# A first step's upper maxima split on VectorE, the last piece's end in two halves, and a new order within the steps

## The edit

VectorE makes the three parts of the first step's upper maxima, which GpSimd made before; GpSimd keeps all others. The last piece (512 tokens) goes through its end in two halves of 256 tokens, `tail`, in six PSUM banks that are free by then; the piece before it keeps its code, placed between them by `LEFT_FINISH`. The key blocks are taken in another order, and the places of the events are new numbers; in `BETWEEN` and `FIRST`, left out here, some 35 of the first step's events move, among them `fill rows 1` from 30 to 29, `weights` from 25 to 18, `spread` from 11 to 15 and `counts` from 36 to 44. ScalarE's `scale` waits for `xt_copied` and moves from place 65 to 7.

```diff
-KEY_ORDER = (0, 3, 6, 7, 4, 5, 1, 2)
+KEY_ORDER = (2, 1, 7, 5, 0, 4, 6, 3)
...
-PV_AT = ((10, 15, 17, 19, 19, 22, 30, 33, 37, 42, 42, 42), (7, 10, 17, 17, 24, 24, 30, 30, 37, 40, 42, 43))
+PV_AT = ((10, 14, 19, 19, 20, 27, 30, 33, 37, 42, 42, 42), (8, 12, 18, 18, 22, 28, 30, 33, 37, 41, 44, 44))
...
-LEFT_FINISH = [('read ot', 1), ('divide', 1), ('store', 0), ('times', 1), ('store', 1), ('read y', 0), ('fill y', 0), ('add', 0), ('read y', 1), ('fill ot', 1), ('fill y', 1), ('add', 1)]
+LEFT_FINISH = [('copy', 0), ('scale', 0), ('copy', 1), ('turn', 0), ('turn', 1), ('add part', 0), ('divide', 0), ('times', 0), ('add part', 1), ('divide', 1), ('times', 1), ('fill y', None), ('fill ot', 0), ('fill ot', 1), ('read ot', 0), ('read ot', 1), ('read y', None), ('add', None), ('store', None), ('fill y', 0), ('fill y', 1), ('gate', 0), ('sum', 0), ('gate', 1), ('sum', 1), ('store', 0), ('store', 1)]
...
     for step, what, *of in ORDER[0]:
-        if step == -1:
+        if step == -1 and what == "PV":
             yield what, PAIRS - 1, 1, of
...
+            def tail(stage, part):
...
+                elif stage == "divide":
+                    dve.wait_ge(S["tail_added"], part + 1)
+                    dve.wait_ge(S["o_done"], LASTP)
+                    dve.reciprocal(rden[:, mine, :], num[:, kept:kept + PB // 2, :, HE]).then_inc(S["tail_inverted"], 1)
...
+                elif stage == "gate":
+                    dve.wait_ge(S["tail_y_full"], part + 1)
+                    dve.wait_ge(S["gate_done"], PIECES)
+                    dve.wait_ge(S["y3_done"], LASTP)
+                    dve.tensor_tensor(y1[:, mine, :], tail_bank("y", part).rearrange("p (n d) -> p n d", n=PB // 2),
+                                      gate[:, kept:kept + PB // 2, :], ALU.mult).then_inc(S["tail_gated"], 1)
...
                 elif what == "MAX":
                     maxima(of[0], 2 * u + par)
+                    if (of[0], u, par) == (1, 0, 0):
+                        max_parts(dve, 1, 0)
...
-                elif what == "PARTS":
-                    max_parts(of[0], 2 * u + par)
+                elif what == "PARTS" and (of[0], u, par) != (1, 0, 0):
+                    max_parts(pool, of[0], 2 * u + par)
```

More of the change, by code:

```diff
@@ L143 @@
 SBANKS, STBANKS = 3, 3
-PV_AT = ((10, 15, 17, 19, 19, 22, 30, 33, 37, 42, 42, 42), (7, 10, 17, 17, 24, 24, 30, 30, 37, 40, 42, 43))
-SU_AT = (1, 1, 2, 3, 4, 5, 6, 7, 8, 8, 10, 11, 11, 12, 14, 14, 15, 16, 17, 18, 19, 20, 22, 23, 25, 26, 26, 27, 27, 29, 30, 31, 32, 33, 34, 34, 35, 38, 38)
+PV_AT = ((10, 14, 19, 19, 20, 27, 30, 33, 37, 42, 42, 42), (8, 12, 18, 18, 22, 28, 30, 33, 37, 41, 44, 44))
+SU_AT = (1, 1, 2, 3, 4, 5, 6, 7, 7, 8, 9, 11, 11, 12, 13, 13, 14, 16, 17, 18, 20, 20, 21, 21, 23, 24, 25, 26, 28, 29, 29, 31, 32, 33, 34, 35, 35, 38, 38)
 assert all(at > units[-1] for ats in PV_AT for at, units in zip(ats, PV_UNITS))
@@ L219 @@
 LAST_FINISH = {35: ['divide', 'times'], 36: ['fill ot'], 37: ['read ot']}
-LEFT_FINISH = [('read ot', 1), ('divide', 1), ('store', 0), ('times', 1), ('store', 1), ('read y', 0), ('fill y', 0), ('add', 0), ('read y', 1), ('fill ot', 1), ('fill y', 1), ('add', 1)]
-PREPARE = {'norm': 0, 'fill xt': 5, 'read xt': 4, 'scan': 13, 'fill q': 12, 'read q': 12, 'mid q': 15, 'low q': 18, 'fill k': 15, 'read k': 19, 'mid k': 23, 'low k': 23, 'split': 24, 'scale': 65, 'fill v': 41, 'read v': 40, 'fill suf': 54, 'read suf': 54}
@@ L226 @@
-FFN = {'halve': 16, 'near': 29, 'far': 41, 'fill ffn': 59, 'read ffn': 58, 'tanh': 61, 'gate': 61, 'shift': 62}
-FINISH = {'divide': 28, 'times': 51, 'fill ot': 65, 'read ot': 65, 'fill y': 68, 'read y': 68, 'add': 68, 'store': 62}
-AT = ({'max 0': 3, 'fill out 0': 7, 'read out 0': 7, 'fill rows 0': 10, 'read rows 0': 10, 'v': 14, 'fill rows 1': 32, 'read rows 1': 32, 'fill out 1': 24, 'read out 1': 33, 'weight 0': 13, 'weight 1': 28, 'parts 0': 7, 'parts 1': 25, 'load 1': 5, 'load 0': 34}, {'max 0': 5, 'fill out 0': 5, 'read out 0': 5, 'fill rows 0': 8, 'read rows 0': 10, 'v': 15, 'fill rows 1': 32, 'read rows 1': 32, 'fill out 1': 32, 'read out 1': 30, 'weight 0': 5, 'weight 1': 38, 'parts 0': 3, 'parts 1': 25, 'load 1': 3, 'load 0': 10})
+LEFT_FINISH = [('copy', 0), ('scale', 0), ('copy', 1), ('turn', 0), ('turn', 1), ('add part', 0), ('divide', 0), ('times', 0), ('add part', 1), ('divide', 1), ('times', 1), ('fill y', None), ('fill ot', 0), ('fill ot', 1), ('read ot', 0), ('read ot', 1), ('read y', None), ('add', None), ('store', None), ('fill y', 0), ('fill y', 1), ('gate', 0), ('sum', 0), ('gate', 1), ('sum', 1), ('store', 0), ('store', 1)]
@@ new lines @@
+PREPARE = {'norm': 2, 'fill xt': 5, 'read xt': 5, 'scan': 15, 'fill q': 12, 'read q': 12, 'mid q': 11, 'low q': 15, 'fill k': 17, 'read k': 18, 'mid k': 15, 'low k': 21, 'split': 26, 'scale': 7, 'fill v': 40, 'read v': 41, 'fill suf': 54, 'read suf': 56}
+FFN = {'halve': 20, 'near': 29, 'far': 42, 'fill ffn': 59, 'read ffn': 59, 'tanh': 61, 'gate': 61, 'shift': 61}
+FINISH = {'divide': 32, 'times': 50, 'fill ot': 62, 'read ot': 62, 'fill y': 65, 'read y': 66, 'add': 64, 'store': 65}
+AT = ({'max 0': 3, 'fill out 0': 7, 'read out 0': 7, 'fill rows 0': 10, 'read rows 0': 9, 'v': 29, 'fill rows 1': 30, 'read rows 1': 31, 'fill out 1': 25, 'read out 1': 32, 'weight 0': 8, 'weight 1': 32, 'parts 0': 5, 'parts 1': 23, 'load 1': 24, 'load 0': 35}, {'max 0': 4, 'fill out 0': 6, 'read out 0': 6, 'fill rows 0': 11, 'read rows 0': 10, 'v': 5, 'fill rows 1': 32, 'read rows 1': 32, 'fill out 1': 34, 'read out 1': 30, 'weight 0': 26, 'weight 1': 38, 'parts 0': 0, 'parts 1': 24, 'load 1': 25, 'load 0': 7})
@@ L347, in events @@
                     yield "FINISH", PIECES - AHEAD, None, [stage]
-FIRST = [('PREPARE', 'fill xt', 0), ('SETUP', 'measure', 0), ('SETUP', 'statistics', 0), ('PREPARE', 'read xt', 0), ('PREPARE', 'read a', 0), ('PREPARE', 'norm', 0), ('PREPARE', 'fill a', 0), ('SETUP', 'v zero', 0), ('PREPARE', 'fill b', 0), ('PREPARE', 'read b', 0), ('SETUP', 'measure', 1), ('SETUP', 'statistics', 1), ('PREPARE', 'norm', 1)]
-BETWEEN = {('measure', 4): 16, ('mask', 1): 25, ('measure', 5): 29, ('statistics', 2): 30, ('mid q', 1): 7, ('statistics', 3): 37, ('read suf', 1): 55, ('fill v', 1): 43, ('weights', 0): 25, ('low k', 0): 7, ('mask', 3): 38, ('diag', 0): 27, ('scale', 0): 21, ('read xt', 1): 2, ('third k', 1): 18, ('read k', 0): 2, ('mid k', 0): 5, ('read v', 1): 43, ('mask', 2): 34, ('measure', 6): 29, ('spread', 0): 11, ('fill rows', 1): 30, ('parts', 1): 31, ('fill a', 1): 4, ('fill v', 0): 37, ('counts', 0): 36, ('max', 1): 28, ('low k', 1): 24, ('first', 0): -1, ('measure', 3): 6, ('read a', 1): 4, ('read b', 1): 9, ('fill q', 0): -1, ('fill suf', 0): 47, ('mid q', 0): -1, ('scan', 0): 39, ('third q', 1): 12, ('read suf', 0): 47, ('fill q', 1): 7, ('fill k', 1): 11, ('read v', 0): 40, ('diag', 3): 43, ('fill xt', 1): 3, ('low q', 0): -1, ('diag', 1): 27, ('fill suf', 1): 55, ('scale', 1): 48, ('mid k', 1): 8, ('weight', 1): 53, ('diag', 2): 37, ('low q', 1): 16, ('v', 0): 43, ('read rows', 1): 35, ('read k', 1): 10, ('scan', 1): 53, ('fill k', 0): 3, ('mask', 0): 13, ('third q', 0): 4, ('measure', 2): 3, ('third k', 0): 10, ('fill b', 1): 4, ('read q', 1): 9, ('read q', 0): -1, ('others', 0): 36, ('others', 1): 44, ('second', 0): 8, ('first', 1): 10, ('load', 0): 14, ('load', 1): 24, ('load', 2): 26, ('second', 1): 28, ('load', 3): 34}
@@ new lines @@
+FIRST = [('SETUP', 'measure', 0), ('PREPARE', 'fill xt', 0), ('PREPARE', 'fill a', 0), ('SETUP', 'statistics', 0), ('PREPARE', 'read xt', 0), ('PREPARE', 'norm', 0), ('SETUP', 'v zero', 0), ('SETUP', 'measure', 1), ('PREPARE', 'read a', 0), ('PREPARE', 'read b', 0), ('PREPARE', 'fill b', 0), ('SETUP', 'statistics', 1), ('PREPARE', 'norm', 1)]
```

(119 more changed lines are left out.)

## The computation

```python
def attention(x, Wqkv, bqkv, Wr, br):             # H = 16 heads of HE = 8
    xh = x.reshape(b, c, h, he).transpose(0, 2, 1, 3)
    qkv = jnp.einsum('bhce,ef->bhcf', xh, Wqkv) + bqkv
    q, k, v = jnp.split(qkv, 3, axis=-1)
    att = jnp.einsum('bhqe,bhke->bhqk', q, k) / jnp.sqrt(jnp.float32(he))
    mask = jnp.tril(jnp.ones((c, c), dtype=att.dtype), k=-1)
    att = softmax(att * mask, axis=-1)
    out = jnp.einsum('bhqk,bhke->bhqe', att, v)
    return out.transpose(0, 2, 1, 3).reshape(b, c, d) @ Wr + br

def ffn(x, weight_fp8, bias, input_scale, weight_scale):
    x_q = jnp.clip(x / input_scale, -448.0, 448.0)
    x_dq = x_q.astype(jnp.float8_e4m3fn).astype(x.dtype) * input_scale
    return jnp.einsum('bsi,oi->bso', x_dq, weight_fp8 * weight_scale) + bias

xn = layernorm(x)
x = x + attention(xn, ...) * silu(ffn(xn, ...))
```

## The kernel as it stood

| | |
|---|---|
| time, median of 3 runs | 543.38 us |
| time of the profiled execution | 543.36 us |
| its span, first to last instruction | 541.6 us |
| TensorE (PE) busy | 511.0 us, 94% |
| VectorE (DVE) busy | 448.8 us, 83% |
| ScalarE (ACT) busy | 451.1 us, 83% |
| GpSimd (POOL) busy | 335.5 us, 62% |
| chain that ended last | PE 77%, DVE 12%, ACT 5%, issue 4% |

### One profiled run, no edit

The page is one execution under the profiler, slowest core; times in us unless marked ns, Lnnn a source line. Parts: engine busy times, 40 slices in busy tenths (PEclk is TensorE's granted clock), DMA queues, the critical chain, the costliest instruction groups (busy, mean ns, idle before and its releaser), DMA issues.

```text
span 541.6 us, 12921 instructions
## 1 busy us (share of the span) xinstructions
PE 511.0 (94%) x4064; PEld 246.2 (45%) x4118; DVE 448.8 (83%) x849; ACT 451.1 (83%) x942; POOL 335.5 (62%) x699
## 2 busy tenths in 40 slices
PE   7868999999999999999999999999999999999885
PEld 3436445443544445553554445553545444443342
DVE  5998889799897989799897989799897989788423
ACT  2727898899889998899888998899888898888981
POOL 3643774658556875758567885658557555763560
PEclk9968999999999999999999999999999999999999
DMA  8668763013411072013412073013512022000000
GB/s 267 130 155 215 169 224 86 2 47 129 137 47 46 1 238 74 19 47 131 135 46 65 3 222 83 14 58 110 157 46 65 3 68 67 23 2 3 3 21 39
DMA packets 41808, 45.96 MB, mean 85 GB/s; under 512 B 2323, under 2 KB 39559, under 8 KB 41479
## 3 DMA queue, kind: packets, MB, share of 16 engines
q1 hardware_dynamic: 41453, 44.48, 28.8%
q10 hardware_dynamic: 288, 0.66, 0.3%
HBM read 21.63 MB, written 20.97 MB: 79 GB/s over the span
## 4 chain that ended last, share of the span: by engine, by line
PE 77%; DVE 12%; ACT 5%; issue 4%; DMA 1%; POOL 0%; another core or an unknown queue 0%; ACTq 0%; DVEq 0%; POOLq 0%
PE pv_ps L1030 25%; PE s_ps L959 20%; PE st_ps L1005 20%; PE mix_ps L869 5%; DVE tops L1210 5%; ACT probs L804 3%; DVE tops L1222 2%; PE mix_ps L891 2%; PE mix_ps L930 1%; ACT diag L771 1%; PE mix_ps L936 1%; DVE stats L1081 1%; DMA x_all<-x 1%; PE mix_ps L911 1%; DVE tops L1232 1%
## 5 line engine op out<-in xcount | busy, mean ns | idle before, releaser
L804 ACT ACTIVATE probs<-st_ps 128x512 f32<-128x512 f32 (+2 forms) x624 | 321.9, 575 | 43.1 <-PE st_ps L1005 37.6
L1210 DVE TENSOR_REDUCE tops<-s_ps 128x1 f32<-128x512 f32 (+4 forms) x465 | 273.9, 632 | 51.6 <-PE s_ps L959 50.6
L959 PE MATMUL s_ps<-k_op,q_op 96*128 96x128 bf16 (+3 forms) x1080 | 196.8, 273 | 9.4 <-DVE tops L1210 4.8
L1005 PE MATMUL st_ps<-q_op,k_op 128*128 128x512 bf16 (+3 forms) x714 | 194.1, 325 | 3.3 <-ACT probs L804 1.7
L1419 POOL TENSOR_SCALAR_AFFINE_SELECT probs<-probs 128x128 f32<-128x128 f32 (+2 forms) x368 | 125.4, 357 | 47.0 <-ACT probs L804 43.3
L1030 PE MATMUL pv_ps<-probs,v_op 128*32 128x512 f32 (+3 forms) x1536 | 153.4, 495 | 0.0
L1005 PEld LDWEIGHTS st_ps<-q_op,k_op 128*128 128x128 bf16 x768 | 68.4, 97 | 122.1 <-ACT probs L804 86.3
L959 PEld LDWEIGHTS s_ps<-k_op,q_op 96*128 96x128 bf16 x1080 | 87.5, 97 | 61.2 <-DVE tops L1210 23.4
L1378 POOL TENSOR_SCALAR_AFFINE_SELECT diag<-diag 128x1024 f32<-128x1024 f32 x64 | 70.7, 1105 | 35.3 <-ACT diag L771 25.9
L771 ACT ACTIVATE diag<-s_ps 128x512 f32<-128x512 f32 x120 | 73.0, 608 | 0.0
L1240 DVE TENSOR_REDUCE tops<-diag 128x8 f32<-128x1024 f32 x60 | 72.5, 1209 | 0.0
(11 more groups left out here) (138 smaller groups left out, 466.4 us busy)
## 6 DMA issues: line engine op xcount, KB each, us to landing
split_dram<-qk_p SPq DMA_DIRECT2D x36, 384.0 KB, 3.4
q_op<-split_dram SPq DMA_DIRECT2D x32, 288.0 KB
k_op<-split_dram SPq DMA_DIRECT2D x32, 288.0 KB
split_dram<-qk_p SPq DMA_DIRECT2D x24, 96.0 KB, 2.2
split_dram<-qk_p SPq DMA_DIRECT2D x12, 192.0 KB, 4.1
out<-y SPq DMA_DIRECT2D x8, 256.0 KB, 2.0
x_all<-x SPq DMA_DIRECT2D x3, 512.0 KB, 7.1
q_op<-q_op SPq DMA_DIRECT2D x2, 512.0 KB, 9.3
```

Of the source, the lines that this page charges most:

```text
L804: act.activation(probs[:, buffer(n, t, RING, NAU), 0:w], st_ps[:, buffer(n, t, STBANKS, NAU), 0:w], ACT.Exp, scale=SCALE)\
L959: mm = pe.matmul(s_ps[:, buffer(n, t, SBANKS, NSU), c * w:(c + 1) * w], q_op[0:MROW, t % OPS, h, P * i:P * (i + 1)], k_op[0:MROW, t % OPS, ...
L1005: mm = pe.matmul(st_ps[:, buffer(n, t, STBANKS, NAU), c * nq:(c + 1) * nq], k_op[:, t % OPS, h, P * kb:P * (kb + 1)], q_op[:, t % OPS, h, ...
L1210: dve.tensor_reduce(tops[:, half, i % 4, heads[0]:heads[-1] + 1, slot], s_ps[:, buffer(n, t, SBANKS, NSU), 0:len(heads) * nk * P].rearrang ...
```

## Expected

The prediction took TensorE to bound the even steps, VectorE the first step and one unhidden chain the end. It summed 543.4 - 2.1 - 0.3 - 0.3 = 540.7 us, range 537.6 to 543.6 us.

## Timing with the edit

Run time went down by 1.0%.

The changed kernel takes 537.77 us (median of 4 runs, 537.41 to 538.18) beside 543.38 us before (median of 4 runs, 543.27 to 543.95): 5.6 us less, a ratio of 0.9895 with a 95% interval from 0.9878 to 0.9912. The forecast of 540.7 us had the right side but half the gain, 2.7 us; the time lies just inside its range, 0.2 us from the lower end.

The account below looks back on a forecast made before the run.

Parts of the forecast that it names:

- the even steps: Steps where TensorE sets the pace: the new order can win or lose only about 8 us over the run; counted -0.3 us.
- The first step: Start, limited by VectorE: upper maxima's five operations move from GpSimd, rows ready about 0.7 us earlier, VectorE's queue longer; counted -0.3 us.
- The end: Last piece's chain after the last copy: in halves whose stages overlap, 7.8 us becomes about 5.7 us; counted -2.1 us.
- The strongest way to the other side: Every step: new key order makes TensorE wait for mask or buffer, 0.15 us in each of 32, +4.8 us; slower 0.14.

## Review

### Why the prediction was wrong in size

**Main cause: the even steps, forecast -0.3 us, worth about -5.6 us.** The kernel got faster because the new order within the 16 steps took away waits of TensorE that came at fixed places in every two steps. With all of that order put back, and the new first step and end kept, the kernel took 543.39 us, where the whole change takes 537.77 and the kernel before 543.38 us. In the middle a step fell from 30.70 to 30.22 us. Most of what was lost there were score products that could not start because VectorE had not yet reduced, or ScalarE not yet copied, the scores in one of three PSUM banks: one such place cost 0.38 us and another 0.37 us, 0.75 of the 0.96 us that two steps gained. The remaining 0.2 us was not followed.

**The failed step** was: "I expect it to move little there, because operand loads, masks and exponentials keep their distance from the products that need them". The prediction had the ceiling in hand, about 1 us of TensorE's gaps in 60 us and 8 us over the run, and then took next to none of it. In the middle nearly all of it was won, 0.94 us in 60 us. The waits of before, from 60 to 520 us, named who released TensorE, VectorE's maxima and ScalarE's diagonal copies (waited for: us, times, longest us):

```profile
PE s_ps L959 <- DVE tops L1210: 4.0, 19, 0.6
PE s_ps L959 <- ACT diag L771: 1.9, 8, 0.5
```

A list of places for exactly these score units was among what the diff changed. The prediction named the distance of loads, masks and exponentials, but not the pace at which score banks come free. Such a list also shows less than is lost: where a product waited, its start came 0.38 us late and the trace showed 0.20 us as idle, because a product's record goes on after the next could start. Two products of 512 columns start 0.22 us apart undisturbed, and each is recorded with 0.38 us. The Trainium skill, "TensorE: Matmul & The Clock Gate", section "Wait — 56ns, not 53.3ns?", gives 215.7 ns from start to start for 512 columns at the higher clock; the trace agrees.

That the time still lies inside the forecast range, 0.2 us from its end, is the range's width and luck: the sum had put the largest effect at -0.3 us.

**No single list of places is the cause.** With the score units' old places alone the kernel took 546.75 us, with the old keys and products alone 563.89 us, with the old side work alone 567.49 us, with all old units and products beside the new side work 573.42 us: all slower than the whole old order. The gain belongs to the order as a whole. What stays open is how small a change of the old order would have won it.

**The first step, forecast -0.3 us, cost about 0.8 us.** The prediction said that the operand rows made from the first step's upper maxima would come about 0.7 us earlier (0.60 us was measured), that they aren't the last thing waited for, and that VectorE's queue grows by as much. All of this came out in kind, and yet it counted the whole as a gain. With the five small operations that split these maxima back on GpSimd and nothing else changed, the kernel took 536.99 us. On VectorE they hold its queue back by 1.01 us at 36 us, where the prediction sized them at 0.7 us, and the first exponential comes 1.00 us later at 48 us. That second shows in every trace, 48.13 to 48.41 us in seven with these operations on VectorE and 47.20 to 47.37 us in three without; the 0.8 us in the time are no larger than the spread of the runs. With the old first order put back as well the median was 536.97 us, but the runs spread from 536.06 to 537.88 us, so what the rest of the new first step does stays open.

**The end, forecast -2.1 us, gained 1.6 us.** With the end in one piece the kernel took 539.41 us. The prediction let the second half's stage run beside the first half's next one, and put the way from the last copy to the last addition at 5.7 us; it took 533.98 - 527.65 = 6.3 us. That halving helps was right and the size was off, for two reasons. In the chain that ended last, VectorE alone, and not a chain through ScalarE, TensorE and VectorE, sets the time from 528.63 to 533.98 us, so that its stages of the two halves stand one behind the other. And an operation on half a piece takes far more than half: 0.43 beside 0.70 us for gate and addition, 0.36 beside 0.56 us for the reciprocal; by these sizes a fixed part of 0.16 us, an estimate. The Trainium skill, "VectorE: DVE Perf Modes", section "The TRN2 errata — SBUF-src ops pay a fixed extra latency per instruction", says that VectorE's operations that read SBUF run slower by a fixed cost for each instruction, not by a factor; the trace agrees in so far as the addition and the reciprocal, which read SBUF, have a fixed part.

The three parts add to -5.6 + 0.8 - 1.6 = -6.4 us, where -5.6 us was measured. With the old steps put back the stretch from 53 to 74 us was 0.7 us longer than in the changed kernel, which would account for the difference; but two executions with the same instructions there took 20.35 and 19.65 us, so it stays open where the 0.8 us belong.

The strongest way to the other side, a key order that makes TensorE wait for a mask or a buffer in every step, did not come with the whole change. At its 0.15 us for each step it would have been worth 2.4 us and not 4.8, as there are 16 steps and not 32. The mechanism is real all the same: with one half of the places old and the other new, TensorE waited up to 2.1 us at a time for GpSimd's masks.

### What to carry to other kernels

Where one engine is busy 98% and the next two 87 to 90%, the last 2% can still be the largest gain of a change: list who ends its waits, see whether they come at the same place in every round, and count the loss from start to start of its instructions, since pipelined records hide a part of each gap. Places in an order are one solution and not a set of knobs: here a half of the new order set beside the other half of the old cost 24 to 30 us, four to five times what the whole gains. Moving small operations to a faster engine shortens their own chain but lengthens that engine's queue; in a stretch that this queue limits it is a loss.

### What the runs showed of the hardware

With every product the same, places alone moved the kernel from 537.77 to 573.42 us, 6.6%. In the first step TensorE's granted clock stands at 0.50, the lower of its levels of 1.2 and 2.4 GHz, in the changed kernel from 32 to 48 us, after TensorE was busy for only 1.85 us of the 4 us from 28 to 32 us:

```profile
28.00:32.00 4.00, 1.85 (x9) 0.68 (x8) 4.00 (x7) 1.51 (x3) 3.35 (x4) 0.88 0.70 154
...
44.00:48.00 4.00, 3.21 (x17) 2.40 (x13) 2.12 (x3) 3.96 (x7) 1.93 (x2) 0.50 0.62 175
48.00:52.00 4.00, 4.00 (x19) 3.02 (x18) 3.93 (x10) 3.39 (x8) 0.20 (x1) 0.56 0.80 226
```

Before, the clock was back at 0.77 from 44 to 48 us and at 1.00 from 48 us. What this costs was not tried by itself. With the old first order and GpSimd's parts put back the clock also came back earlier (0.71 from 44 to 48 us, where it stood at 0.50 with GpSimd's parts alone); the medians are the same, 536.97 and 536.99 us, but two of the first one's four runs took 536.1 us, and whether the clock made these faster is open.
